# Row sums as adds on two engines, routing moved into the second attention, longer register loads, part of the quantising on ScalarE

### What does this kernel compute?

```python
def layer(x, ctx, gate_a, gate_f, attention, ffn):
    x = x + jnp.tanh(gate_a) * attention(_layernorm(x), ctx)
    return x + jnp.tanh(gate_f) * ffn(_layernorm(x))     # layer 0, then layer 1

# layer 0 attention: 16 heads of 16, 1024 queries by 1024 keys
q = _fq_sym(q, axis=-1)
k = _fq_sym(k, axis=-1)
v = _fq_sym(v, axis=2)
attn = jax.nn.softmax(jnp.einsum('bhqd,bhkd->bhqk', q, k).astype(jnp.float32), axis=-1)
attn = _fq_unsigned(attn, axis=-1)     # scale = row maximum / 255, round, clip
out = jnp.einsum('bhqk,bhkd->bhqd', attn, v)
...
# layer 1 attention: 32 matrices of 32 channels, softmax over 256
sm = jax.nn.softmax(jnp.einsum('bdm,bdn->bmn', qh, kh) * scale, axis=-1)
ret = jnp.einsum('bmn,bcn->bcm', sm, vh)
...
# layer 0 ffn: 32 experts of 176 units, 8 for each token, out of 4 of 8 groups
# layer 1 ffn: 32 experts of 96 units, the 6 best for each token
h = jax.nn.silu(x @ wg.T) * (x @ wu.T)
acc = acc + cw[:, None] * (h @ wd.T)     # for each expert, cw is 0 where it was not chosen
shared = jax.nn.silu(x @ sWg.T) * (x @ sWu.T) @ sWd.T
return acc + shared
```

### What does the change do?

- Row sums: the 8 or 6 rows of a token were added by one reduction over a strided view. They are now added in halves, by adds over contiguous rows. GpSimd adds the first halves of tiles 2 to 7 in layer 0, as before, and now those of tiles 1, 3, 5 and 7 in layer 1.
- The routing of layer 1 is issued earlier in the loop of the second attention, and all four units are in that loop; before, unit 3 and the end of unit 2 stood among the shared experts. `choose0` and `place` are cut into more parts, with the same operations.
- The first weights of layer 1's experts are loaded behind the row sums' loads, not ahead of them.
- TensorE loads 16 expert numbers at a time, not 4.
- `goes_to` (the destination of 4 blocks' rows) is cut in three parts, which run over the three blocks ahead of the group.
- From step 61 of the first attention on, ScalarE quantises every fourth step, and GpSimd the others. A few other parts of that loop move by one to four steps.

```diff
-XS_RING, Y_RING, Y2_RING, IDX = 8, 4, 3, 4
+XS_RING, Y_RING, Y2_RING, IDX, LOADS = 8, 4, 3, 4, 16
...
+        def on_act(s):
+            return s >= 61 and s % 4 == 3
+        def p16_made(s):
+            mine = on_act(s)
+            return c2["p16_act" if mine else "p16"], sum(1 for i in range(s + 1) if on_act(i) == mine)
...
-                sp.wait_ge(cf["g_ps"], LAST[0])
-                for first in range(0, 8, 4):
-                    tiles_in(1, first, 4, cw["gu1"])
-                sp.wait_ge(cf["x_sh"], NT)
-                shared_in(1)
                 layer_out(0)
                 for t in range(NT):
                     sums_in(0, t)
-                    if 2 <= t < 6:
-                        tiles_in(1, 4 * t, 4, cw["gu1"])
+                    if t >= 2:
+                        tiles_in(1, 4 * (t - 2), 4, cw["gu1"])
+                shared_in(1)
...
-                    n = min(IDX, BLOCKS[layer] - b)
+                    n = min(LOADS, BLOCKS[layer] - b)
...
-                    if kind == "routed" and index % IDX == 0:
+                    if kind == "routed" and index % LOADS == 0:
...
-                for i in range(2 * NT + 6):
+                for i in range(2 * NT + 9):
+                    u, at = divmod(i - 10, 4)
+                    if at == 0 and 0 <= u < NT // 2:
+                        route(1, u)
                     if i < 2 * NT:
                         scores1(i)
                     if 2 <= i < 2 * NT + 2:
...
                         turn1(i - 2, 1)
                     if 5 <= i < 2 * NT + 5 and i % 2 == 1:
                         attend1((i - 5) // 2)
-                    u, at = divmod(i - 8, 4)
-                    if at == 3 and u >= 0:
-                        x_transposed(1, u)
-                    elif at == 0 and u >= 1:
-                        route(1, u - 1)
-                    elif at == 2 and u >= 1:
-                        rank(1, u - 1)
+                    if at == 3 and 0 <= u + 1 < NT // 2:
+                        x_transposed(1, u + 1)
+                    elif at == 1 and 0 <= u < NT // 2:
+                        rank(1, u)
                 for i in range(LAST[1] - FIRST[1] + 2):
-                    if i == 1:
-                        rank(1, 2)
-                    elif i == 2:
-                        x_transposed(1, 3)
-                    elif i == 4:
-                        route(1, 3)
-                    elif i == 7:
-                        rank(1, 3)
-                    elif i == 11:
+                    if i == 5:
                         spread(1)
                     ffn(1, i)
...
+                def quantize(s):
+                    act.wait_ge(c2["exp"], s + 1)
+                    act.wait_ge(*pT_landed(s - P_RING))
+                    act.activation(p16[:, s % P_RING, :], e[:, s % 2, :], ACT.Identity, bias=lift[:, 0:1],
+                                   scale=PMAX).then_inc(c2["p16_act"], 1)
...
-                def goes_to(q):
-                    layer, _, b, _ = units[q]
+                def goes_to(layer, b, part):
                     n = min(IDX, BLOCKS[layer] - b)
                     blocks, slots = slice(b, b + n), slice(b % XS_RING, b % XS_RING + n)
...
-                    dve.tensor_copy(idxi[:, slots], idxf[:, blocks]).then_inc(cf["idx"], n)
+                    if part == 0:
+                        step(dve.tensor_tensor(own[:, 0:n, :], expert_no[:, :].unsqueeze(1).to_broadcast([P, n, EXPERTS]),
+                                               block_expert[:, blocks].unsqueeze(2).to_broadcast([P, n, EXPERTS]),
+                                               ALU.is_equal))
+                    elif part == 1:
+                        for i in range(b, b + n):
+                            dve.wait_ge(xs_in[i % XS_RING], 16 * ring_turn(layer, i, XS_RING))
+                        step(dve.tensor_tensor(both[:, 0:n, :, :], xs[:, slots, D:].rearrange("p n (c e) -> p n c e", c=2),
+                                               own[:, 0:n, :].unsqueeze(2).to_broadcast([P, n, 2, EXPERTS]), ALU.mult))
+                    else:
+                        if ring_turn(layer, b, XS_RING) > 1:
+                            dve.wait_ge(cf["y_sb"], done_before(layer, b + n - 1, XS_RING))
+                        step(dve.tensor_reduce(dot[:, slots, :], both[:, 0:n, :, :], AX.X, ALU.add))
+                        step(dve.copy_predicated(idxf[:, blocks], filled[:, blocks], dot[:, slots, 0]))
+                        for i in range(b, b + n):
+                            earlier = ring_turn(layer, i, Y_RING) - 2
+                            if earlier > 0:
+                                dve.wait_ge(y_out[i % Y_RING], 16 * earlier)
+                        dve.tensor_copy(idxi[:, slots], idxf[:, blocks]).then_inc(cf["idx"], n)
...
-                    if q < end and routed(q) and units[q][2] % IDX == 0:
-                        goes_to(q)
+                    if q < end and routed(q):
+                        b = units[q][2]
+                        if b == 0:
+                            for part in range(3):
+                                goes_to(layer, 0, part)
+                        if b % IDX and b - b % IDX + IDX < BLOCKS[layer]:
+                            goes_to(layer, b - b % IDX + IDX, b % IDX - 1)
+                def pooled(layer, t):
+                    return t >= 2 if layer == 0 else t % 2 == 1
                 def routed_sum(layer, t):
-                    k = TOP[layer]
+                    n = TOP[layer] // 2 * D
+                    y = y2[:, t % Y2_RING, :]
                     dve.wait_ge(cf["x_sh"], NT * (layer + 1))
-                    if layer == 0 and t >= 2:
-                        k = k // 2
-                        dve.wait_ge(cf["half"], t - 1)
+                    if pooled(layer, t):
+                        dve.wait_ge(cf["half"], sum(1 for i in range(layer * NT + t + 1) if pooled(i // NT, i % NT)))
                     else:
                         dve.wait_ge(*y2_landed(layer, t))
-                    step(dve.tensor_reduce(acc[:, t % 2, :], y2[:, t % Y2_RING, 0:k * D].rearrange("p (k d) -> p d k", k=k),
-                                           AX.X, ALU.add))
+                        step(dve.tensor_tensor(y[:, 0:n], y[:, 0:n], y[:, n:2 * n], ALU.add))
+                    if layer == 0:
+                        step(dve.tensor_tensor(y[:, 0:2 * D], y[:, 0:2 * D], y[:, 2 * D:4 * D], ALU.add))
+                    else:
+                        step(dve.tensor_tensor(y[:, D:2 * D], y[:, D:2 * D], y[:, 2 * D:3 * D], ALU.add))
+                    step(dve.tensor_tensor(acc[:, t % 2, :], y[:, 0:D], y[:, D:2 * D], ALU.add))
                     dve.tensor_tensor(x[:, t, :], x[:, t, :], acc[:, t % 2, :], ALU.add).then_inc(cf["sum"], 1)
-                def unit_sums(u):
-                    routed_sum(0, 2 * u)
-                    routed_sum(0, 2 * u + 1)
+                def sums_normed(u):
...
+                routed_sum(0, 0)
+                routed_sum(0, 1)
+                sums_normed(0)
+                for i in range(2 * NT + 9):
+                    u, at = divmod(i - 11, 4)
+                    if at == 0 and 0 <= u < NT // 2:
+                        choose1(0, u)
+                        choose1(1, u)
                     if i < 2 * NT:
                         row_max1(i)
                     if 1 <= i <= 2 * NT:
...
                         turned1(i - 2)
                     if 6 <= i < 2 * NT + 6 and i % 2 == 0:
                         tile_out1((i - 6) // 2)
-                    if i in (1, 5, 9):
-                        unit_sums(i // 4 + 1)
-                    u, at = divmod(i - 13, 4)
-                    if at == 0 and u >= 0:
-                        choose1(0, u)
-                        choose1(1, u)
-                        place(0, 1, u)
-                    elif at == 1 and u >= 0:
-                        place(1, 1, u)
+                    if i < 12 and i % 4 < 2:
+                        routed_sum(0, i // 4 * 2 + 2 + i % 4)
+                        if i % 4 == 1:
+                            sums_normed(i // 4 + 1)
+                    if at == 0 and 0 <= u < NT // 2:
+                        for part in range(4):
+                            place(part, 1, u)
+                    elif at == 1 and 0 <= u < NT // 2:
+                        place(4, 1, u)
+                        place(5, 1, u)
...
-                def half_sum(t):
-                    pool.wait_ge(*y2_landed(0, t))
-                    part = y2[:, t % Y2_RING, 0:4 * D]
-                    pool.tensor_tensor(part, part, y2[:, t % Y2_RING, 4 * D:8 * D], ALU.add).then_inc(cf["half"], 1)
+                def half_sum(layer, t):
+                    n = TOP[layer] // 2 * D
+                    pool.wait_ge(*y2_landed(layer, t))
+                    part = y2[:, t % Y2_RING, 0:n]
+                    pool.tensor_tensor(part, part, y2[:, t % Y2_RING, n:2 * n], ALU.add).then_inc(cf["half"], 1)
...
```

(146 more changed lines are left out.)

2 lines of the change are left out of this document (1 added, 1 removed).

### Where does the old version spend its time?

The page is one execution under the profiler, slowest core; times in us unless marked ns, Lnnn a source line. Parts: engine busy times, 40 slices in busy tenths (PEclk is TensorE's granted clock), DMA queues, the critical chain, the costliest instruction groups (busy, mean ns, idle before and its releaser), DMA issues.

```text
span 995.9 us, 19955 instructions
## 1 busy us (share of the span) xinstructions
PE 739.6 (74%) x5595; PEld 543.5 (55%) x5595; DVE 586.3 (59%) x1344; ACT 443.4 (45%) x1057; POOL 499.9 (50%) x579
## 2 busy tenths in 40 slices
PE   5637787777775877999999999246775569898940
PEld 4524444444443655777777777124454447777730
DVE  5998778969876453444444444355574335454438
ACT  4527786566763201444444444044452015555530
POOL 4423776687887441333333333165367544555530
PEclk9867777566575898999999999656686779999985
DMA  8905999799998874666666664871008235655546
GB/s 277 334 1 109 183 172 154 138 219 206 204 184 166 275 255 129 191 200 194 200 190 195 194 191 150 328 279 43 1 28 233 105 113 155 183 167 175 171 154 203
DMA packets 221971, 175.49 MB, mean 176 GB/s; under 512 B 146586, under 2 KB 200810, under 8 KB 220842
## 3 DMA queue, kind: packets, MB, share of 16 engines
q1 hardware_dynamic: 207866, 132.52, 52.6%
q0 software_dynamic: 13728, 41.17, 11.5%
q10 hardware_dynamic: 272, 0.52, 0.2%
HBM read 87.92 MB, written 52.69 MB: 141 GB/s over the span
## 4 chain that ended last, share of the span: by engine, by line
issue 30%; POOL 21%; PE 13%; DVE 12%; DMA 7%; ACT 5%; SPq 1%; another core or an unknown queue 1%; POOLq 0%; DVEq 0%; ACTq 0%
POOL y_dram L1690 14%; DMA pT<-p 5%; ACT e L1156 5%; DVE acc L1545 4%; POOL p L1667 4%; DVE nmax L1297 3%; PE psum L1026 2%; PE psum L993 2%; PE psum L982 2%; POOL W L1706 1%; PE psum L1067 1%; PE psum L1054 1%; SPq L837 1%; DMA W<-y_dram 1%; POOL W L1698 1%
## 5 line engine op out<-in xcount | busy, mean ns | idle before, releaser
L1690 POOL DMA_INDIRECT y_dram<-ybuf,idxi x174 | 167.1, 961 | 234.4 <-ACT ybuf L1205 211.8
L1493 DVE COPY hT<-psum 88x256 f32<-88x256 f32 (+2 forms) x214 | 74.3, 347 | 253.4 <-issue 120.9
L993 PE MATMUL psum<-W,xTs 128*128 x696 | 195.2, 403 | 12.8 <-issue 9.0
L1156 ACT ACTIVATE e<-psum,nmax 128x1024 f32<-128x1024 f32 x128 | 142.5, 1113 | 75.8 <-POOL p L1667 42.9
L1297 DVE TENSOR_REDUCE nmax<-psum 128x1 f32<-128x1024 f32 x128 | 153.0, 1220 | 36.4 <-PE psum L860 23.2
L1667 POOL TENSOR_SCALAR p<-e 128x1024 f16<-128x1024 f32 x128 | 134.3, 1049 | 76.5 <-ACT e L1156 50.0
L860 PE MATMUL psum<-kstack,qstack 128*128 128x512 bf16 x256 | 109.0, 522 | 45.3 <-ACT e L1156 43.0
L1195 ACT ACTIVATE sg<-psum 128x176 f32<-128x176 f32 (+2 forms) x214 | 60.8, 285 | 176.8 <-PE psum L993 64.1
L1680 POOL DMA_INDIRECT xs_dram<-xaug,posi x112 | 110.3, 985 | 55.8 <-issue 33.2
L993 PEld LDWEIGHTS psum<-W,xTs 128*128 128x128 f32 x696 | 114.6, 190 | 38.1 <-issue 17.9
L1205 ACT ACTIVATE ybuf<-psum,dot 128x256 f32<-128x256 f32 x174 | 82.4, 473 | 103.6 <-PE psum L1026 93.5
(11 more groups left out here) (238 smaller groups left out, 1233.1 us busy)
## 6 DMA issues: line engine op xcount, KB each, us to landing
xs<-xs_dram SPq DMA_DIRECT2D x174, 160.0 KB
W<-in_wffn SPq DMA_DIRECT2D x17, 1024.0 KB, 8.5
xs_dram<-zeros SPq DMA_DIRECT2D x2, 5120.0 KB, 25.9
oT<-in_wffn SPq DMA_DIRECT2D x96, 88.0 KB
osb_v<-in_wffn SPq DMA_DIRECT2D x94, 88.0 KB
W<-y_dram SPq DMA_DIRECT2D x8, 1024.0 KB, 6.5
W<-y_dram SPq DMA_DIRECT2D x8, 768.0 KB, 4.5
W<-in_wffn SPq DMA_DIRECT2D x4, 768.0 KB
```

The source lines that it names most:

```text
L993: last = pe.matmul(out, xTs[:, n % 2, k, :], Wv[layer][:, k, :, :, bass.DynSlice(of_block[q], 1), :], start=k == 0, stop=k == KD - 1)
L1156: act.activation(e[:, s % 2, :], bank(s_bank(s), 2), ACT.Exp, bias=nmax[:, s % S_RING:s % S_RING + 1], accum_out=esum[:, t, head:head + 1] ...
L1690: pool.indirect_dma_start(y_dram[layer][:, :], bass.IndirectOffsetOnAxis(idxi[:, slot:slot + 1], 0), ybuf[:, b % Y_RING, :], None).then_in ...
```

### How long did it take before?

| what | us |
| --- | --- |
| kernel, median of 3 runs (lowest, highest) | 999.68 (999.0, 1001.76) |
| the profiled execution, its own time | 997.66 |
| its span in the profile | 995.9 |
| PE / DVE / ACT / POOL busy | 739.6 / 586.3 / 443.4 / 499.9 |
| busy from 100 to 200 us: PE, DVE, ACT, POOL; DMA share | 75.31, 83.57, 71.30, 67.07; 0.95 |
| busy from 200 to 300 us: PE, DVE, ACT, POOL; DMA share | 75.50, 79.23, 65.83, 83.40; 1.07 |
| busy from 450 to 500 us (ffn of layer 0): PE, DVE, ACT, POOL | 50.00, 23.21, 21.34, 19.37 |
| busy from 850 to 900 us (ffn of layer 1): PE, DVE, ACT, POOL | 45.51, 25.11, 28.97, 27.86 |

### What did the forecast say?

Bound stage by stage: all-engine chains in both attentions, TensorE in layer 0's blocks, TensorE and GpSimd in layer 1's, GpSimd's scatters between, VectorE last. 5 + 8 + 3 + 12 + 8 + 2 - 12 = 26 us gained: 973 us, range 953 to 990.

### What happened to the run time?

The edit cost 7.8% of the run time.

The changed kernel takes 1080.56 us (median of 9 runs, 1073.8 to 1082.73), against 999.69 us before (10 runs). The ratio is 1.0783, with a 95% interval of 1.0751 to 1.0815: the change costs 81 us.

What follows compares the result with a forecast made beforehand.

Steps and rivals of the forecast that it cites:

- The register loads: TensorE's loads of 16: bursts of 4.3 us, 2.5 us showing five times in layer 0, 12 us lost; layer 1 no gain.
- `goes_to` over three blocks: Blocks of layer 1: splitting `goes_to` over blocks gives 8 us of gain.
- ScalarE's share of the quantising: First attention: gives 2 us of gain, as the DMA engines are at 0.95 to 1.07 there.
- Sums and routing in the second attention: Second attention: 8 us from shorter sums, 3 from loads not queuing behind weights, 12 from layer 1's scatters ending sooner.
- the bare routing chain of the last unit: Behind the second attention: last unit's routing stands bare; costs 20 us in the case for slower (chance of slower 0.04).
- The last sums: Last eight row sums, at the end: stage falls from 25 us only to about 20, limited by loads; 5 us gained.
- The strongest case that I had set against my forecast: Long register loads stall TensorE in both layers (30 us), bare routing chain costs 20 us: about 1015 us; slower 0.04.

### Why was the prediction wrong?

The main cause of the measured 81 us is the register loads of 16. Put into the kernel before by themselves they cost 67 us (1068.57 against 1001.65 us), and with loads of 4 put back into the changed kernel it took 1022.48 us where it had taken 1080.56. I had forecast 973 us with a range of 953 to 990, 26 us faster.

**The register loads: right direction, a fraction of the size. This is the step that failed.** TensorE now loads 16 expert numbers at a time, not 4, and I had put 12 us of loss on that in layer 0, none in layer 1 and nothing ahead of either. Four things were wrong in it.

- I took one load instruction to cost 0.33 us whatever its length, and a burst (the load and the work on its 16 values) to take 4.3 us. The load takes 333 ns for 4 values in the kernel before and 1257 ns for 16 in the changed one: 77 ns for each further value. Whole bursts took about 1.5 us for 4 values and 5.8 us for 16. The Trainium skill, "Runtime: NRT & Kernel Launch", section "Instruction fetch mechanics", gives about 200 ns for a register in bulk loads; the table here is in SBUF, and the measured 77 ns decides. That the cost goes by the value, as that page has it, the trace bears out.
- So the idle time was 3.7 us, not 2.5. The queued matmuls cover about 2.1 us of a burst: of 5.8 us with 16 values 3.7 showed, and of 3.0 us with 8 values (475.6 to 478.6 us, put into the kernel before) 0.8. A burst of 4 fits under them in layer 0 (all intervals between blocks but one are 2.5 us), and what is longer sticks out. TensorE was fully busy there, so nothing is caught up later.
- I left out the clock. Behind one such gap in layer 0 of the changed kernel the granted clock was 0.59, and the two blocks there lost 5.6 us where the engine was idle for 3.7. That is why layer 0 lost 33.2 us in the changed kernel, not 12: 18.9 us of idle time and 14.3 us of slower matmuls. In layer 1, where I had expected long gaps to replace short ones at no loss, the kernel before with loads of 16 took 162.7 us for the blocks, against 134.8: the short gaps of 0.66 us had left the clock at 1.00, and with gaps of 5.03 us (loads of 16) or 1.99 us (loads of 8) the clock fell.
- I counted no loss for the burst ahead of each layer's first block. With loads of 16 put into the kernel before, the stages there grew by 5.6 and 6.1 us.

**`goes_to` over three blocks: I had 8 us of gain.** Alone in the kernel before, the split made it 4.4 us slower (ratio 1.0046, interval 1.0022 to 1.0069). Moved work is not removed work, and the part that was moved ahead asks for rows that have not landed yet: at the fifth block of layer 0 VectorE waited 4.83 us for them, TensorE 2.04 us behind it, and the clock was 0.51 over the 3.4 us that followed. Those two intervals between blocks hold 4.0 us, all that layer 0 lost. What made the blocks of layer 1 3.4 us longer stays open. The changed kernel itself, with its loads of 16, has no long interval there.

**ScalarE's share of the quantising: I had 2 us of gain.** Taking it away from the changed kernel (with loads of 4) saved 9.6 us. GpSimd's busy time from 192 to 320 us did fall from 104.4 to 83.5 us, but the 16 operations on ScalarE waited 13.5 us for the transposing DMA, in front of exponentials that everything else waits for. I had noted that the DMA engines were full there, and should have asked which engine would stand in that queue.

**Sums and routing in the second attention: I had 8, 3 and 12 us of gain. The gain arose and was then lost.** From the last block of layer 0 to the end of the last token scatter the kernel before took 189.5 us and the changed one 169.8: 20 us gained of my 23. But the first block of layer 1 started 26.9 us after the last scatter, where it had started 9.3 us after it (24.8 us with loads of 4), so 2 us were left. The shared experts had not been done. Instructions of ScalarE on the timeline, changed kernel (L1200 is a part of a shared step):

```profile
813.83 0.28 ACT L1200 ACTIVATE sg<-psum 128x128 f32<-128x128 f32 x1 [4.67 <-remote]
822.26 0.28 ACT L1200 ACTIVATE sg<-psum 128x128 f32<-128x128 f32 x1 [8.15 <-remote]
840.46 0.28 ACT L1200 ACTIVATE sg<-psum 128x128 f32<-128x128 f32 x1 [17.92 <-remote]
846.83 0.28 ACT L1200 ACTIVATE sg<-psum 128x128 f32<-128x128 f32 x1 [6.10 <-remote]
```

Of the 16 steps TensorE had started 5 when the scatters ended at 841.7 us; the other 11 followed. "Remote" is what the profile calls a release from a queue that it does not know. The kernel before has such waits too (for VectorE, 7 of them, at most 7.9 us; here up to 19.1 us). In the changed kernel, in the one with loads of 4 and in the one that also leaves out ScalarE's share, ScalarE's longest such wait (17.9 to 18.7 us) ended within 1.2 us of the end of the last scatter. That points at the scatters and does not show them as the cause: what the waits are stays open, and no run tested it. I had named the bare routing chain of the last unit as a danger, but it was not what stood there.

**The last sums: I had 5 us of gain, and the stage grew by 1.7 us.** I had divided 11.07 us by five loads and taken 2.2 us for the rate of loading. In the kernel before, three of those loads were issued within 1 us and the other two at 971.6 and 974.7 us, each after VectorE had freed a slot of the ring of three, so the figure was no rate of loading. In the changed kernel tiles came about 3 us apart all the same: a load is issued only when a slot is free, and then took 6.0 us in the median to land (4.5 before). Where GpSimd makes a tile's first add, it takes 1.80 us and not VectorE's 0.96, so the slot is freed later. Beside GpSimd's add, one add of VectorE took 2.05 us, not 0.43. The Trainium skill, "SBUF — State Buffer", section "SBUF: two separate sides", calls the port pair of these two engines "an exclusive lock, not a bandwidth split"; the trace agrees: VectorE's add started 0.02 us after GpSimd's 1.79 us add and ended 0.28 us after it.

**The whole.** Of the 81 us, the loads of 16 are 58 to 67, ScalarE's share is about 10, and the `goes_to` split at most about 4; each was measured by itself or with loads of 4, and they need not add up. With the loads of 4 and without ScalarE's share the kernel is still 1% slower than before (ratio 1.0099). Of the rest that lies ahead of the first block of layer 0 (398.6 against 389.6 us, one profile of each), no run told the cause: the parts of the first attention's loop that moved by one to four steps were not put back alone. The strongest case that I had set against my forecast named the right mechanism, long register loads that stall TensorE in both layers, and priced it at 30 us; I gave slower a chance of 0.04.

### What carries over to other kernels?

A register load on an engine that is the bottleneck is free only as long as it hides under work that is already queued. Batching such loads turns many hidden ones into few bare ones, so ask how much is queued at that point before you ask how many instructions are saved. Price a gap on TensorE with the clock behind it, not only with its idle time: here the 16 values cost 3.7 us of idling and 5.6 us of time. And an operation that is moved to another engine takes its waits with it; look at what stands behind it there.

### What did the runs show of the hardware?

- TensorE's register load from SBUF took 333, 629 and 1257 ns for 4, 8 and 16 values (medians), with 146 and 18 ns more for each value to compute and check it. Whole bursts took about 1.5, 3.0 and 5.8 us.
- The granted clock fell behind idle times of 1.99 us in layer 1 (0.89 over 60 us, matmuls of 1.31 us against 0.81), and stayed at 1.00 with idle times of 0.66 us in the kernel before. In layer 0 loads of 8, with intervals 1 us too long, left it at 1.00, while one idle time of 2.04 us, with `goes_to` split in the kernel before, was followed by 0.51 over 3.4 us.
- One VectorE add of 256 values per partition took 2.05 us beside an add on GpSimd and 0.43 us by itself.
